# When rows are scattered to their experts, and who loads the first expert's weights

## The chip, the cores and the metric

The kernel runs on one core of a Trainium2 chip. The time is the device time of one execution in microseconds, smaller is better. Before the change it is 1706.23 us, the median of three runs (1705.69 to 1706.85).

The engines are PE (TensorE, matmuls; PEld is its weight load), DVE (VectorE), ACT (ScalarE), POOL (GpSimd) and SP, which here only issues DMAs. Each works through its own list of instructions in order and waits on semaphores for the others.

## The reference

Input `x` is 128 sequences of 64 rows of 128 values (8192 rows). Four layers follow, each added to `x` after a layer norm, with a gate:

```python
x = x + tanh(g_xattn[0]) * L0_xattn(layernorm(x), ctx, ctx)   # 16 heads of 8, score bias -decay*|i-j|
x = x + tanh(g_ffn[0])   * L0_ffn(layernorm(x))               # 8 experts, the best 2 for each row
x = x + tanh(g_xattn[1]) * L1_xattn(layernorm(x), ctx, ctx, mask)
x = x + tanh(g_ffn[1])   * L1_ffn(layernorm(x))               # quantised layers and a convolution

# L0_ffn: router, two largest of eight, their weights normalised
probs = softmax(ln(xf) @ router_w.T + router_b)
topw, topi = top_k(probs, 2)
topw = topw / sum(topw)
h = gelu(ln_e(xf) @ W1_e.T + B1_e); y_e = h @ W2_e.T + B2_e    # for each expert e
```

## The kernel before

The rows are 64 tiles of 128 (`NT` = 64). Three blocks run one after another, and at the end of each all engines wait for each other: `layer0`, `expert_groups`, `attention_ffn`.

`layer0` is a software pipeline over steps k = 0 to `STEPS`-1. In step k tile k is normalised (DVE, L534), tile k-2 gets its projections (PE, L302) and scores, tile k-3 gets its score bias and row maxima (DVE, L540 and L546) and the subtraction of the maxima, the shift (POOL, L788), tile k-4 its exponential (ACT, L450), tile k-5 is transposed (L332), tile k-6 multiplied with the values (L341) and divided (L550, L559), tile k-8 is added to `X` (L564) and its statistics taken (L568), and tile k-10 gets its router product (L360). `LX` to `LL` are these lags.

DVE then routes the tiles in eleven groups, `SIZES` = 8, 8, 8, 8, 8, 6, 6, 4, 4, 2, 2. `route(r, i)` is operation i of group r: 0 to 16 are the norm, 18 takes the router's product from PE, 19 to 31 find the two best experts, 32 is a scan over rows, 33 carries its end to the next group, PE then counts ranks across partitions, and 36 to 40 give the slot of each row (L674). Nearly every operation needs the result of the one before. A group has seven phases of six operations, phase p in step `LAST[r]` + 8 + p, so its slots come in phase 7; the operations of the groups that are under way take turns, j = 0 to 5. The sequence of DVE in a step is: score bias, layer norm, `rows(t)` for the tiles in `sent[k]`, routing, row maxima, division, sum to `X`, statistics.

`rows(t)` (L696) writes tile t, normalised, into buffer t % `XR` (8 buffers) and waits until that buffer's last scatter has landed. POOL does the shift of step k and then `scatter(t)` (L794) for the tiles in `sent[k]`: two indirect DMAs each, one for each of the row's two experts, into the table `rows_in` in HBM. `sent` gives one tile a step from step 23 on, two a step from step 56 on. Tiles 46 to 51 have their slots in step 66 and go in steps 67 to 69; the last, 62 and 63, in step 79. When the steps are over, DVE works out a table (L762 to L775) that says which of 39 row groups (512 rows) belongs to which expert: `owner` (L770) and `row_group` (L775). POOL waits for all scatters, and the block ends.

`expert_groups` runs over the 39 groups. SP loads for group t the weights of its expert (L865, 579 KB) and its rows (L867, 256 KB) into one of four buffers each. PE transposes the rows (L879), DVE scales them (L921), PE makes the hidden layer (L887), ACT its GELU (L911), PE the output (L894). PE's order is: transposes of group t, hidden of t-1, output of t-2. `attention_ffn` does the last two layers.

Of the kernel before, what the change touches and what calls it, by code (L numbers as in the profile page):

```python
# [31 lines left out]
G4 = 4  # L32
# [39 lines left out]
def build(nc, a, out):  # L72
    keep = ExitStack()
    with keep:
# [16 lines left out]
        with ExitStack() as ctx:  # L91
# [4 lines left out]
            row_group = held("row_group", [P, NGR], I32)  # L96
            prep = {"mask": held("maski", [P, S], I32), "W2": held("W2f", [P, FM, D])}
            layer0(nc, a, X, ident, gate, weight, slot, owner, row_group, att, ffn, prep, xs, ys)
            expert_groups(nc, a, ident, gate, owner, row_group, xs, ys, passed, att, ffn, prep)
# [3 lines left out]
def layer0(nc, a, X, ident, gate, weight, slot, owner, row_group, att, ffn, prep, xs, ys):  # L103

    with ExitStack() as ctx:
# [19 lines left out]
        ctxT = sb("ctxT", [P, T])  # L125
# [37 lines left out]
        XR = 8  # L163
# [42 lines left out]
        def raws_until(k):  # L206
            return sum(step_of(r, R_RAW) <= k for r in range(NR))

        def sels_until(k):
            return sum(step_of(r, R_SEL) <= k for r in range(NR))  # L210


        def route_job(k):
            return LO <= k < NT + LL or any(k == step_of(r, R_RANK) for r in range(NR))
# [12 lines left out]
        POOL_FILLS = 8 + 2 * len(keep)  # L227
        block = ctx.enter_context(nc.Block())
# [7 lines left out]
        def _(sp):  # L236
# [37 lines left out]
            sp.wait_ge(s["clear_out"], 16)  # L274

        @block.tensor
        def _(pe):
# [67 lines left out]
            def route(k):  # L345
# [15 lines left out]
                for r in range(NR):  # L361
                    if k == step_of(r, R_RANK):
# [120 lines left out]
        def _(dve):  # L483
# [86 lines left out]
            def route(r, i):  # L570
# [14 lines left out]
                elif i == 36 or i == 37:  # L585
                    dve.wait_ge(s["route_ps"], route_jobs(step_of(r, R_SEL) - 1))
# [184 lines left out]
            steps3[0] += 1  # L771
# [911 lines left out]
```

## Time and profile before

| | us |
|---|---|
| median of three runs | 1706.23 |
| profiled execution, its own time | 1699.43 |
| its span | 1697.8 |

The page of the profiled execution, in part:

```profile
PE 1530.3 (90%) x20035; PEld 1196.4 (70%) x20035; DVE 1183.3 (70%) x2972; ACT 973.6 (57%) x1855; POOL 694.6 (41%) x573
...
PE   5999999996499999958999999999999999999965
...
POOL 2335666777200000025765544445544444333300
PEclk9999999996699999978999999999999999999986
```

The first line is the busy time of each engine and its share of the span. The others cut the span into 40 slices of 42.4 us; a digit is the busy share in tenths, and `PEclk` is the clock that TensorE was granted, in tenths of the full one. `layer0` fills the first ten slices and a bit, `expert_groups` goes up to the seventeenth, and the rest is `attention_ffn`.

### The profile page before, as it was taken

What the parts mean: (1) busy time and instruction counts of PE and PEld (TensorE: products, weight loads), DVE (VectorE), ACT (ScalarE), POOL (GpSimd) and SP (SyncE); (2) the same over time, 40 slices, a digit from 0 to 9 for tenths busy, and PEclk for the clock granted to TensorE, in tenths of its full rate; (3) what the DMA queues carried; (4) which work ended last, traced back from release to release, by engine and by line L of the source; (5) the groups of instructions that cost most, each with busy time, mean ns of one, the idle gap of its engine ahead of it and who ended that gap; (6) DMA issues with size and microseconds to landing.
All of it is one profiled execution on the core that took longest, in us unless ns stands there. A gap on an engine that the chain in (4) does not pass through costs nothing.

```text
span 1697.8 us, 50196 instructions
## 1 busy us (share of the span) xinstructions
PE 1530.3 (90%) x20035; PEld 1196.4 (70%) x20035; DVE 1183.3 (70%) x2972; ACT 973.6 (57%) x1855; POOL 694.6 (41%) x573
## 2 busy tenths in 40 slices
PE   5999999996499999958999999999999999999965
PEld 3777777775277777746787777877777777787743
DVE  5788888898121221227789888888888888877775
ACT  3878787872233333314566666666666666666644
POOL 2335666777200000025765544445544444333300
PEclk9999999996699999978999999999999999999986
DMA  9999950011344445411100000000000000000000
GB/s 282 403 387 380 373 192 25 29 33 41 113 143 158 140 150 158 144 60 28 33 28 18 18 23 21 21 21 21 22 22 21 21 21 15 12 12 15 7 8 18
DMA packets 86884, 154.25 MB, mean 91 GB/s; under 512 B 10448, under 2 KB 33104, under 8 KB 86416
## 3 DMA queue, kind: packets, MB, share of 16 engines
q1 hardware_dynamic: 74352, 123.85, 21.8%
q0 software_dynamic: 11312, 27.02, 4.8%
q8 instruction: 153, 2.51, 0.6%
q10 hardware_dynamic: 1008, 0.40, 0.1%
q14 instruction: 59, 0.48, 0.1%
HBM read 57.64 MB, written 93.59 MB: 89 GB/s over the span
## 4 chain that ended last, share of the span: by engine, by line
PE 25%; DVE 12%; issue 9%; ACT 8%; POOL 1%; DMA 0%; ACTq 0%; DVEq 0%; POOLq 0%
PE L1psM L1171 7%; PE L1psY L1122 3%; PE L1psY L1129 3%; PE L1psY L1114 3%; ACT L1PT L1284 2%; DVE L1am L1530 2%; PE L1psS L1140 2%; PE L1psT L1163 2%; ACT L1hc L1301 2%; DVE L1hs L1525 1%; PE L1psF L1188 1%; PE L1psF L1196 1%; PE L1psT L1149 1%; ACT L1OT L1289 1%; ACT L1KT L1263 1%
## 5 line engine op out<-in xcount | busy, mean ns | idle before, releaser
L1601 POOL TENSOR_TENSOR L1sc<-L1sc,L1rden 128x1024 f32<-128x1024 f32 x64 | 138.9, 2170 | 283.0 <-DVE L1rden L1492 282.9
L911 ACT ACTIVATE GhT<-GpsH,Gwx 128x512 f32<-128x512 f32 x156 | 107.2, 687 | 187.9 <-PE GpsH L887 187.4
L927 DVE TENSOR_TENSOR Gyg<-GpsY,Gwx 128x512 f32<-128x512 f32 x39 | 27.0, 692 | 228.0 <-PE GpsY L894 228.0
L788 POOL TENSOR_TENSOR L0sc<-L0sc,L0top 128x1024 f32<-128x1024 f32 x64 | 121.6, 1900 | 149.4 <-DVE L0top L546 149.3
L1596 POOL TENSOR_TENSOR L1sc<-L1sc,L1top 128x1024 f32<-128x1024 f32 x64 | 121.9, 1904 | 131.1 <-DVE L1top L1483 131.0
L1313 ACT ACTIVATE L1z<-L1psF,L1nround,L1scl 128x512 f32<-128x512 f32 x51 | 39.7, 778 | 234.4 <-DVE L1scl L1538 234.4
L894 PEld LDWEIGHTS GpsY<-Gwx,GhT 128*128 128x128 f32 x1248 | 145.2, 192 | 17.7 <-issue 17.7
L1171 PE MATMUL L1psM<-L1WO,L1OT 128*128 128x128 f32 x1024 | 129.5, 280 | 31.2 <-DVE X L1544 31.1
L1122 PEld LDWEIGHTS L1psY<-L1xnT,L1WQ 128*128 128x128 f32 x1024 | 129.1, 193 | 30.8 <-ACT L1xnT L1258 17.2
L1114 PE MATMUL L1psY<-L1cx,L1WK 128*128 128x128 f32 x1024 | 137.3, 278 | 10.4 <-DMA L1cx<-in_ctxT 10.4
L894 PE MATMUL GpsY<-Gwx,GhT 128*128 128x128 f32 x1248 | 145.6, 275 | 0.0
L1171 PEld LDWEIGHTS L1psM<-L1WO,L1OT 128*128 128x128 f32 x1024 | 119.3, 192 | 37.0 <-issue 35.7
L1122 PE MATMUL L1psY<-L1xnT,L1WQ 128*128 128x128 f32 x1024 | 142.6, 283 | 0.0
L887 PE MATMUL GpsH<-GxT,Gwx 128*128 128x512 f32 x312 | 141.9, 598 | 0.0
L972 POOL DMA_DIRECT2D rows_out<-Gyg x39 | 21.1, 542 | 288.4 <-issue 288.4
L1611 POOL DMA_INDIRECT L1yr<-rows_out,slot x128 | 123.1, 962 | 37.4 <-issue 30.6
L794 POOL DMA_INDIRECT rows_in<-L0xr,slot x128 | 124.6, 973 | 33.5 <-issue 30.8
L1129 PE MATMUL L1psY<-L1WV,L1cx 128*64 128x512 f32 x512 | 126.2, 613 | 9.1 <-ACT L1QT L1268 9.1
L1114 PEld LDWEIGHTS L1psY<-L1cx,L1WK 128*128 128x128 f32 x1024 | 126.1, 194 | 10.7 <-DMA L1cx<-in_ctxT 10.6
L1263 ACT ACTIVATE L1KT<-L1psY 128x512 f32<-128x512 f32 x128 | 77.4, 605 | 69.0 <-PE L1psY L1114 67.7
L314 PE MATMUL L0psS<-L0KT,L0QT 32*64 32x256 f32 x1024 | 87.4, 410 | 14.8 <-ACT L0V L444 7.2
L1509 DVE SCALAR_TENSOR_TENSOR L1hc<-L1psF,F_taps,L1hc 128x504 f32<-128x504 f32 x60 | 44.5, 742 | 78.8 <-ACT L1hc L1301 78.7
(248 smaller groups left out, 3741.7 us busy)
## 6 DMA issues: line engine op xcount, KB each, us to landing
rows_in<-L0zero SPq DMA_DIRECT2D x1, 34560.0 KB, 95.6
rows_out<-L0zero SPq DMA_DIRECT2D x1, 34560.0 KB, 196.3
Gwx<-in_experts SPq DMA_DIRECT2D x39, 579.0 KB, 4.2
Gxg<-rows_in SPq DMA_DIRECT2D x39, 256.0 KB, 4.3
rows_out<-Gyg POOLq DMA_DIRECT2D x39, 256.0 KB, 4.3
L1cx<-in_ctxT SPq DMA_DIRECT2D x64, 64.0 KB, 1.8
out<-X SPq DMA_DIRECT2D x64, 64.0 KB, 1.7
L0ctxT<-in_ctxT SPq DMA_DIRECT2D x1, 2560.0 KB, 19.3
```

The source lines that it names most:

```text
L788: nc.gpsimd.tensor_tensor(sc[:, t % 4, :, :], sc[:, t % 4, :, :], top[:, t % 2, :].unsqueeze(2).broadcast_to([P, H, S]), ALU.subtract).the ...
L794: nc.gpsimd.indirect_dma_start(xs, bass.IndirectOffsetOnAxis(ap=slot[:, t, k:k + 1].bitcast(U32), axis=0), xr[:, t % XR, :], None).then_in ...
L887: mm(psH[:, m, :], wx[:, w, m * P:(m + 1) * P], xT[:, u, :], start=True, stop=True).then_inc(s["h_ps"], 1)
L894: last = mm(psY[:, u, i, :], hT[:, u, m, i * P:(i + 1) * P], wx[:, w, o2 + m * D:o2 + (m + 1) * D], start=(m == 0), stop=(m == FM - 1))
L911: nc.scalar.activation(hT[:, u, m, :], psH[:, m, :], ACT.Gelu, bias=wx[:, w, ob1 + m:ob1 + m + 1]).then_inc(s["h_ready"], 1)
L1114: last = mm(psY[:, c, i * P:(i + 1) * P], WK[:, j * P:(j + 1) * P], cx[:, t % CR, :], start=True, stop=True)
L1122: last = mm(psY[:, c, i * P:(i + 1) * P], WQ[:, j * P:(j + 1) * P], xnT[:, t % 2, :], start=True, stop=True)
L1129: last = mm(psY[64 * p:64 * p + 64, b, :], cx[:, t % CR, 64 * b:64 * b + 64], rhs, start=True, stop=True)
L1171: last = mm(psM[:, 1, :], OT[:, t % 2, i, :], WO[:, i, :], start=(i == 0), stop=(i == HP - 1))
L1596: nc.gpsimd.tensor_tensor(sc[:, t % SR, :, :], sc[:, t % SR, :, :], broad(top[:, t % 2, :]), ALU.subtract).then_inc(s["shifted"], 1)
L1601: nc.gpsimd.tensor_tensor(sc[:, t % SR, :, :], sc[:, t % SR, :, :], broad(rden[:, t % 2, :]), ALU.mult).then_inc(s["probs_ready"], 1)
L1611: nc.gpsimd.indirect_dma_start(yr[:, t % YR, k, :], None, ys, bass.IndirectOffsetOnAxis(ap=slot[:, t, k:k + 1].bitcast(U32), axis=0)).then ...
```

## The change

There are four edits, all in `layer0` and at the start of `expert_groups`.

Routing groups of four or two tiles (`FAST`) have five phases instead of seven: operations 0 to 11, 12 to 17, 18 to 33, 34 and 35, 36 to 40. Groups of eight or six keep theirs. The operations of a phase are spread over j = 0 to 5, so in phase 3 two or three of one group follow each other. `STEPS` falls from 83 to 80.

`sent` is made with a credit that grows by 1.25 a step (2.0 from step 67, 4.0 from step 72), is capped at 4, and pays 1 for each tile. Worked out, the lists hold:

| steps | tiles a step before | tiles a step after |
|---|---|---|
| 23 to 30 | 1, 1, 1, 1, 1, 1, 1, 1 | 4, 1, 1, 1, 1, 0, 0, 0 |
| 31 to 38, 39 to 46, 47 to 54 | the same | the same as 23 to 30 |
| 55 to 60 | 1, 2, 2, 2, 1, 0 | 4, 1, 1, 1, 1, 0 |
| 61 to 66 | 2, 2, 2, 0, 0, 0 | 3, 1, 2, 0, 0, 0 |
| 67 to 72 | 2, 2, 2, 0, 2, 2 | 4, 2, 2, 2, 0, 0 |
| 73 to 79 | 0, 0, 2, 2, 2, 0, 2 | 4, 0, 2, 0, 2, 0, 0 |

`XR` is 12 instead of 8.

The weights and rows of the first four groups are loaded at the end of `layer0`'s list on SP: the weights once `owner` is there and the projections are over (their buffer is that of `ctxT`, now called `stage`), the rows once every scatter has landed and `row_group` is there. In `expert_groups` SP skips these four.

```diff
@@ layer0
-        ctxT = sb("ctxT", [P, T])
+        ctxT = stage
-        XR = 8
+        XR = 12
-        R_RAW, R_RANK, R_SEL = 4, 6, 7
-        STEPS = NT + LO + R_SEL + 4
-
-        def step_of(r, phase):
-            return LAST[r] + LO + phase
+        SLOW = [range(6 * p, 6 * p + 6) for p in range(7)]
+        FAST = [range(0, 12), range(12, 18), range(18, 34), range(34, 36), range(36, 41)]
+        PHASES = [SLOW if SIZES[r] > 4 else FAST for r in range(NR)]
+
+        def phase_of(r, op):
+            return next(p for p, ops in enumerate(PHASES[r]) if op in ops) + 1
+
+        RAW, RANK, SEL = ([LAST[r] + LO + phase_of(r, op) for r in range(NR)] for op in (18, 35, 36))
+        STEPS = SEL[-1] + 4
@@
         sent = [[] for _ in range(STEPS)]
-        for r in range(NR):
-            for t in range(FIRST[r], LAST[r] + 1):
-                k = step_of(r, R_SEL) + 1
-                while len(sent[k]) >= (1 if k < 56 else 2) or any(sent[k + 1:]):
-                    k += 1
-                sent[k].append(t)
+        credit, waiting = 0.0, []
+        for k in range(STEPS):
+            for r in range(NR):
+                if SEL[r] + 1 == k:
+                    waiting.extend(range(FIRST[r], LAST[r] + 1))
+            credit = min(credit + (1.25 if k < NT + LS else 2.0 if k < NT + LO else 4.0), 4.0)
+            while waiting and credit >= 1.0:
+                sent[k].append(waiting.pop(0))
+                credit -= 1.0
@@ block.sync
             sp.wait_ge(s["clear_out"], 16)
+            wx, xg = expert_tiles(stage)
+            sp.wait_ge(s["qkv_ps"], NT)
+            sp.wait_ge(s["table_step"], OWNER_FOUND)
+            for t in range(4):
+                e = sp.value_load(owner[0:1, t:t + 1], min_val=0, max_val=E - 1)
+                sp.dma_start(wx[:, t:t + 1, :], a["experts"][bass.ds(e, 1), :, :].rearrange("e p f -> p e f")).then_inc(w_in[t], 16)
+            for w in range(XR):
+                sp.wait_ge(out[w], 32 * ((NT - w + XR - 1) // XR))
+            sp.wait_ge(s["table_step"], GROUPS_FOUND)
+            rows_in = xs.rearrange("(g p i) d -> g p (i d)", p=P, i=G4)
+            for t in range(4):
+                g = sp.value_load(row_group[0:1, t:t + 1], min_val=0, max_val=XGROUPS - 1)
+                sp.dma_start(xg[:, t:t + 1, :, :].rearrange("p o i d -> p o (i d)"),
+                             rows_in[bass.ds(g, 1), :, :].rearrange("g p f -> p g f")).then_inc(x_in0[t], 16)
@@ block.vector
             def routes(k, j):
                 for r in range(NR):
-                    phase = k - step_of(r, 0)
-                    if 1 <= phase <= R_SEL:
-                        route(r, 6 * (phase - 1) + j)
+                    phase = k - LAST[r] - LO - 1
+                    if 0 <= phase < len(PHASES[r]):
+                        ops = PHASES[r][phase]
+                        for i in ops:
+                            if (i - ops[0]) * 6 // len(ops) == j:
+                                route(r, i)
@@ expert_groups, block.sync
             def load(t, u, w, z8):
+                if isinstance(t, int) and t < 4:
+                    return
```

## Rows read from the trace of the kernel before

**Rows 1.** Table of stages: us, busy us (count) of each engine, granted clock, DMA share, GB/s.

```profile
140.00:310.00 170.00, 165.95 (x2329) 129.21 (x2322) 143.75 (x387) 136.20 (x301) 114.43 (x91) 1.00 0.61 215
...
411.00:436.00 25.00, 4.23 (x18) 3.78 (x18) 9.32 (x46) 1.45 (x3) 18.61 (x20) 0.50 0.16 51
...
436.00:455.00 19.00, 7.79 (x21) 4.30 (x22) 3.19 (x6) 3.90 (x5) 0.00 (x0) 0.57 0.54 183
```

**Rows 2.** Timeline of steps 34 and 35: start us, us, engine, line, instruction, [idle before].

```profile
202.29 1.90 POOL L788 TENSOR_TENSOR L0sc<-L0sc,L0top 128x1024 f32<-128x1024 f32 x1 [1.24 <-DVE L0top L546]
...
203.81 0.49 PE L302 MATMUL L0psQ<-L0ctxT,L0wk 128*128 128x128 f32 x2
...
205.09 0.34 DVE L534 TENSOR_SCALAR L0xn<-X,L0mean,L0rstd 128x128 f32<-128x128 f32 x1
...
208.65 1.06 ACT L450 ACTIVATE L0sc<-L0sc 128x1024 f32<-128x1024 f32 x1
...
209.43 0.49 PE L302 MATMUL L0psQ<-L0ctxT,L0wk 128*128 128x128 f32 x2
```

**Rows 3.** Timeline of steps 31 to 33: one shift on POOL, ACT's work two steps on.

```profile
184.44 1.90 POOL L788 TENSOR_TENSOR L0sc<-L0sc,L0top 128x1024 f32<-128x1024 f32 x1 [0.58 <-DVE L0top L546]
...
197.43 1.06 ACT L450 ACTIVATE L0sc<-L0sc 128x1024 f32<-128x1024 f32 x1
...
199.53 0.37 ACT L438 ACTIVATE L0QT<-L0psQ,L0bq 128x128 f32<-128x128 f32 x1 [1.04 <-PE L0psQ L308]
```

**Rows 4.** Timeline of steps 57 to 59, where POOL has two tiles in a step.

```profile
336.31 0.59 DVE L696 TENSOR_SCALAR L0xr<-X,L0mean,L0rstd 128x128 f32<-128x128 f32 x2
...
341.31 1.91 POOL L788 TENSOR_TENSOR L0sc<-L0sc,L0top 128x1024 f32<-128x1024 f32 x1
...
346.11 0.49 PE L302 MATMUL L0psQ<-L0ctxT,L0wk 128*128 128x128 f32 x2
...
347.67 2.58 DVE L534 TENSOR_SCALAR L0xn<-X,L0mean,L0rstd 128x128 f32<-128x128 f32 x1
...
348.25 1.91 POOL L788 TENSOR_TENSOR L0sc<-L0sc,L0top 128x1024 f32<-128x1024 f32 x1
...
351.99 0.49 PE L302 MATMUL L0psQ<-L0ctxT,L0wk 128*128 128x128 f32 x2
```

**Rows 5.** Timeline of step 66 and of the scatters behind it.

```profile
384.97 0.20 DVE L661 TENSOR_TENSOR L0first<-L0psR,L0first 128x48 f32<-128x48 f32 x1
...
386.06 1.22 DVE L546 TENSOR_REDUCE L0top<-L0sc 128x16 f32<-128x1024 f32 x1
...
389.84 0.98 POOL L794 DMA_INDIRECT rows_in<-L0xr,slot  x1 [0.58 <-DVE L0xr L696]
...
390.25 0.19 DVE L626 TENSOR_REDUCE L0m<-L0logits 128x4 f32<-128x32 f32 x1
...
390.47 0.19 DVE L628 SCALAR_TENSOR_TENSOR L0first<-L0logits,L0m 128x32 f32<-128x32 f32 x1
...
404.13 0.29 DVE L568 BATCH_NORM_STATS2 L0stats<-X 128x6 f32<-128x128 f32 x1
...
434.44 0.95 POOL L794 DMA_INDIRECT rows_in<-L0xr,slot  x1 [0.30 <-DMA rows_in<-L0xr,slot]
```

**Rows 6.** Timeline of the hand-over from the first block to the second.

```profile
419.97 0.27 DVE L770 TENSOR_SCALAR owner<-L0ownerf 128x39 int32<-128x39 f32 x1
...
439.58 1.28 ACT L911 ACT_TABLE_LOAD   x1 [17.50 <-PEq L105]
...
440.57 0.36 SPq L865 DMA_DIRECT2D Gwx<-in_experts  x1
...
441.72 0.34 SPq L867 DMA_DIRECT2D Gxg<-rows_in  x1
...
445.10 1.12 PE L879 MATMUL GpsX<-ident,Gxg 128*128 128x128 f32 x4 [29.09 <-DMA Gxg<-rows_in]
...
449.24 1.06 PE L887 MATMUL GpsH<-GxT,Gwx 128*128 128x512 f32 x1
```

More of the change, by code:

```diff
@@ L96, in build, with layer0 @@
             row_group = held("row_group", [P, NGR], I32)
+            stage = held("stage", [P, T])
+            w_in = [ctx.enter_context(nc.semaphore(f"w_in{w}")) for w in range(4)]
+            x_in = [ctx.enter_context(nc.semaphore(f"x_in{w}")) for w in range(4)]
             prep = {"mask": held("maski", [P, S], I32), "W2": held("W2f", [P, FM, D])}
-            layer0(nc, a, X, ident, gate, weight, slot, owner, row_group, att, ffn, prep, xs, ys)
-            expert_groups(nc, a, ident, gate, owner, row_group, xs, ys, passed, att, ffn, prep)
+            layer0(nc, a, X, ident, gate, weight, slot, owner, row_group, att, ffn, prep, xs, ys, stage, w_in, x_in)
+            expert_groups(nc, a, ident, gate, owner, row_group, xs, ys, passed, att, ffn, prep, stage, w_in, x_in)
         attention_ffn(nc, a, X, ident, gate, att, ffn, weight, slot, ys, out)
-def layer0(nc, a, X, ident, gate, weight, slot, owner, row_group, att, ffn, prep, xs, ys):
+def layer0(nc, a, X, ident, gate, weight, slot, owner, row_group, att, ffn, prep, xs, ys, stage, w_in, x_in0):
     with ExitStack() as ctx:
@@ L206, in raws_until @@
         def raws_until(k):
-            return sum(step_of(r, R_RAW) <= k for r in range(NR))
+            return sum(RAW[r] <= k for r in range(NR))
         def sels_until(k):
-            return sum(step_of(r, R_SEL) <= k for r in range(NR))
+            return sum(SEL[r] <= k for r in range(NR))
         def route_job(k):
-            return LO <= k < NT + LL or any(k == step_of(r, R_RANK) for r in range(NR))
+            return LO <= k < NT + LL or k in RANK
         def route_jobs(k):
@@ L361, in route @@
                 for r in range(NR):
-                    if k == step_of(r, R_RANK):
+                    if k == RANK[r]:
                         n = SIZES[r]
@@ L615, in route @@
                 elif i == 18:
-                    dve.wait_ge(s["route_ps"], route_jobs(step_of(r, R_RAW) - 1))
+                    dve.wait_ge(s["route_ps"], route_jobs(RAW[r] - 1))
                     c = raw_at + 64 * (r % 2)
@@ L771, in _ @@
             steps3[0] += 1
+            assert steps3[0] == OWNER_FOUND
             link(vec.tensor_tensor(past[:], past[:], groups[:].unsqueeze(1).broadcast_to([P, NGR, E]), ALU.mult))
@@ L824, in _, with expert_tiles, expert_groups @@
             for w in range(XR):
-                pool.wait_ge(out[w], 32 * (NT // XR))
-def expert_groups(nc, a, ident, gate, owner, row_group, xs, ys, passed, att, ffn, prep):
+                pool.wait_ge(out[w], 32 * ((NT - w + XR - 1) // XR))
+def expert_tiles(stage):
+    n = 4 * EXW
+    return (stage[:, 0:n].rearrange("p (w f) -> p w f", w=4),
+            stage[:, n:n + 4 * G4 * D].rearrange("p (w i d) -> p w i d", w=4, i=G4))
+def expert_groups(nc, a, ident, gate, owner, row_group, xs, ys, passed, att, ffn, prep, stage, w_in, x_in):
     with ExitStack() as ctx:
@@ L837, in expert_groups @@
         W = G4 * P
-        wx = sb("wx", [P, 4, EXW])
-        xg = sb("xg", [P, 4, G4, D])
+        wx, xg = expert_tiles(stage)
         xT = sb("xT", [P, 2, W])
@@ L846, in expert_groups @@
         s = {n: sem(n) for n in ["x_ps", "xT_ready", "h_ps", "h_ready", "y_ps", "y_ready"]}
-        w_in = [sem(f"w_in{w}") for w in range(4)]
-        x_in = [sem(f"x_in{w}") for w in range(4)]
         y_out = [sem(f"y_out{u}") for u in range(2)]
```

4 lines of the change are left out of this document (3 added, 1 removed).

## The prediction

> **What bounds the kernel now.** I read the page first. PE is the busiest engine, but the line of 40 slices shows holes in which its granted clock falls as well: at the tenth and eleventh slice, and about the seventeenth. The change touches only what lies before and inside the first hole, so everything after some 460 us should move as a block. The table of stages says what limits each stretch [rows 1]. From 140 to 310 us PE is busy 165.95 of 170 us at the full clock (its 2.4 GHz level), so the first pipeline is PE's. Its matmul L302 starts at 203.81 and again at 209.43: one tile in 5.62 us [rows 2]. From 411 to 436 us PE is busy 4.23 of 25 us, and POOL 18.61 us. That is POOL's run of scatters: the first starts at 389.84, the last at 434.44, every one 1.26 us after the last with hardly an exception [rows 5]. So the end of the first block is set by how many scatters are left at 389.84 (tiles 46 to 63: 18 tiles, 36 DMAs) and by when the first may start.
>
> In step k POOL does the shift of tile k-3 (1.90 us) and then the scatters of that step. The shift of step 31 starts at 184.44 [rows 3]. A step with two tiles cost POOL 348.25 - 341.31 = 6.94 us where nothing made it wait [rows 4]; a tile is two scatters, 2.53 us, so a step with one tile costs 4.4 us.
>
> **Part 1, who is sent when.** The new list isn't even. Credit goes on growing while nothing waits, up to 4, so when a routing group of eight is ready (steps 23, 31, 39, 47, 55) four tiles go in one step, then one in each of the next four steps, then none in three. Before, it was one in each step. The burst step costs POOL 6.94 + 2 x 2.53 = 12.0 us against a period of 5.6. The twelve row buffers carry this without a wait for a buffer: a burst writes buffers whose last tile was sent at least eight steps earlier.
>
> What is queued behind the burst on POOL is the next shift. I work it out for step 31. DVE now writes four rows ahead of its reduction L546 where it wrote one. Two rows take 0.59 us [rows 4], and L534, the same instruction on the same shape, takes 0.34 for one [rows 2], so a further row is 0.25 us, and the shift starts 0.75 us later, at 185.2. POOL is then free at 197.2, and the next shift ends at 199.1. Its exponential on ACT started at 197.43, and after it ACT waited 1.04 us for PE [rows 3]. The exponential is thus 1.7 to 1.8 us late against a slack of 1.04. About 0.8 us reaches PE, which has no idle time to give it back.
>
> The shifts after it are late by 1.2 us less each step (4.4 against 5.6): about 5, 4, 2.8 and 1.6 us, and their exponentials are in time. But a shift that is late by 1 to 4 us falls on another part of DVE's step. L534 takes 0.34 us, and took 2.58 us when it met the shift of 348.25, ending as that shift did [rows 2, 4]. I expect one such hold of up to 1.9 us in a burst. DVE idles 0.5 to 1 us a step, 26 of 170 us in 30 steps [rows 1], so part of it is absorbed. What came through to PE in the like case of before is small: with two tiles in each of steps 56 to 58, one PE period went from 5.62 to 351.99 - 346.11 = 5.88 us [rows 2, 4]. I take 0.3 us a burst, bounds 0 and 2.
>
> The Trainium skill ("SBUF — State Buffer", section "SBUF: two separate sides") says more than the row: any DVE instruction with two SBUF inputs or in a two-port mode, and the GpSimd instruction that it meets, exclude each other for the whole instruction. By that rule most routing operations would be held too, and the sum of this part would be some 16 us, as in rival (b).
>
> Sum: 5 bursts x (0.8 + 0.3) = 5.5 us, bounds 0 (all absorbed) and 16. The two-tile steps 56 to 58 go, and with them 0.3 us. Steps 61 to 63 send six tiles as before, in another order, and end POOL's work at the same time: nothing. Part 1 is +5.2 us.
>
> **Part 2, the tail.** No tile above 45 can go before step 67 in either version, since the group 46 to 51 has its slots in step 66 in both. The 18 tiles are still 36 scatters in one queue: (434.44 - 389.84)/35 = 1.274, times 36 = 45.9 us [rows 5]. Slots that are found sooner don't shorten that; they could only lengthen it, if POOL ran dry. DVE's operations of one group depend on each other: alone they follow every 0.22 us (390.25 to 390.47), while two groups in turn gave ten in 386.06 - 384.97 = 1.09 us, one every 0.11 [rows 5]. The new phases put up to 16 operations of one group behind each other, three at a time between those of another. Step 72 has 5 + 16 + 12 of them: per sixth 0.11 + (0.11 + 0.37) + (0.11 + 0.22) = 0.92, in all 5.5 us. Counted so, steps 66, 68 and 70 lengthen by 2.5, 1.2 and 2.9 us, and step 67 loses 0.7. The last statistics (404.13 [rows 5]) then come at 410, the rows of tile 56 at 415.6, and POOL gets to tile 56 after 20 scatters, at 389.8 + 2.5 + 25.5 = 417.8. It does not run dry, by 2 us; for the tiles behind it the margin is larger. Nothing is won, nothing lost.
>
> But step 66 sits ahead of the first scatter. Its ten routing operations took 1.09 us; now there are 5 and 16. That is 6 x 0.22 + 10 x 0.22 = 3.5 us, 2.4 more, and the rows of tile 46 and the first scatter (389.84) move by as much, and with them the end of the tail. Bounds 0.5 and 3.5, since part may hide behind PE. Six more operations in step 64 cost 1.2 us, but the shift behind them (at 378) waited for POOL and not for DVE: nothing. Part 2 is +2.4 us.
>
> **Part 3, the loads.** SP waits for the owners (L770, 419.97) and issues four weight loads under the tail. The first pair of loads of before was landed within 445.10 - 440.57 = 4.5 us, so these are done by 430 [rows 6]. The tail hides them; without it they would cost 4 x 1.15 us, the distance of two issues (440.57 to 441.72). The four row loads come after the last scatter has landed, at some 437 (call it E, with 439.58 the first instruction of the new block). Before, PE's first transposes were at 445.10, and the first hidden matmuls at 449.24, behind the second group's transposes, which waited for their rows [rows 6]. Now SP reads an index and issues at E+0.9, +2.05, +3.2, +4.35, and only then reaches the end of the block, at E+4.7; the other engines wait for it there. With the same 2.6 us to change blocks, PE starts at E+7.3 = 444.3, but with everything landed: two sets of transposes of 1.1 us at half clock, L921 0.8, hidden matmuls at 446.8. Gain 2.4 us, bounds 1 and 4.5. It is less than eight loads suggest, as four of them now stand ahead of the barrier. The granted clock is 0.50 (the 1.2 GHz level) in the tail and 0.57 in the mean from 436 to 455 us [rows 1]; I leave its return as it was.
>
> **Sum:** +5.2 + 2.4 - 2.4 = +5.2 us. The profiled execution took 1699.43 us (its span 1697.8 and 1.6 around it), which would become 1704.6; the median of the three runs is 1706.23. The differences are microseconds of one stage, so I add them to the median: 1711.4.
>
> **Rivals.**
> (a) The bursts are absorbed. For it: six tiles in three steps cost PE 0.26 us [rows 4]. Against it: there the lateness grew by 1.3 us a step, here by 6.4 at once, over a slack of 5.5: from the end of the shift at 204.19 to its exponential at 208.65, and 1.04 [rows 2, 3]. Then 0 - 0.3 + 2.4 - 2.4: 1705.9.
> (b) A chain of holds. Each late shift stops DVE at the first instruction that shares its way to SBUF. Three a burst are 5.7 us, less four steps x 0.8 of DVE's idle time, 2.5 us; with the 0.8, 5 x 3.3 = 16.5, less 0.3, and parts 2 and 3 cancel: 1722.4. Against it: of the shifts at 341 and 348 us only single instructions were held, and PE lost 0.26 us.
> (c) Faster, by the hand-over. It decides if SP's four issues overlap with the other engines' way to the barrier, so that the hidden matmuls come 4.5 us sooner, and if the bursts are absorbed and PE hides step 66 down to 0.5 us: -0.3 + 0.5 - 4.5, 1701.9. For it: the waits for rows at the start go for certain. Against it: the four issues lie on the way to the barrier.
> (d) The change doesn't do what it says. It doesn't: rows aren't sent evenly, and the tail keeps its 36 scatters. That is in the forecast. If the old pace held in spite of the list, (a) is what remains.
>
> **How the numbers follow.** About 0.2%, 3.4 us, is what a measurement of this kernel can tell from no change. Forecast 0.50 (its own range 1708 to 1716; 0.08 of it within 0.2%), (a) 0.22, (b) 0.13, (c) 0.15, of which 0.02 within 0.2%. Faster 0.13; same 0.08 + 0.22 + 0.02 = 0.32; slower 0.42 + 0.13 = 0.55. The range leaves out the lower half of (c) and the upper part of (b): 1702 to 1720.
>
> **What would show it.** In the trace after: eight scatters in a row near 141, 187, 234, 281 and 328 us, the next shift 12 us behind the one before, ACT's L450 waiting for POOL, and a period of L302 of over 6 us in each of five places; L534 or a routing operation of over 1.5 us after each burst. The first scatter of the tail near 397.5 instead of 389.84, 36 of them without a gap until 443, the weight loads inside that stretch, four row loads behind it, and PE's first hidden matmuls some 10 us after E. It is wrong if L302 keeps 5.62 us with the bursts there (then (a)), if POOL runs dry before tile 56 (add that gap), or if the hand-over from the last landing to the first hidden matmul keeps its 12 us.

## The result and the profile after

The changed kernel takes 1718.39 us (median of 20 executions, 1705.70 to 1726.96); the kernel before, in the same rounds, 1706.78 us (20, 1703.76 to 1711.59). The ratio is 1.0054, with a 95% interval of 1.0033 to 1.0075: 9 us slower, 6 to 13. The 20 times of the changed kernel have a hole in the middle: eight lie from 1705.70 to 1711.70, twelve from 1716.63 to 1726.96. The times of before have none. The granted clock, averaged over an execution, goes with the groups: 0.953 to 0.959 in the eight (0.956 in the mean), 0.945 to 0.954 in the twelve (0.948). The profiled execution took 1720.31 us (span 1718.7) and is one of the twelve. That of before took 1699.43 us, 4.3 us under the fastest of its 20, so a difference against it comes out larger than one of medians. Four executions of the experiments below, at 1814.13 and 8273.78 us (before), 2607.28 (e3_loads) and 3979.74 (e5_no55), are of a slow state and stand in no median below and no ratio.

From the page of after (busy times; busy tenths in 40 slices, here of 43.0 us):

```profile
PE 1559.2 (91%) x20035; PEld 1219.7 (71%) x20035; DVE 1190.6 (69%) x2972; ACT 972.0 (57%) x1855; POOL 694.3 (40%) x573
...
PEclk9999999956599999997999999999999999999986
```

PE is 28.9 us busier with the same 20035 matmuls, and the ninth slice of the clock has a 5 where it had a 9. The table of stages of after (us, busy us (count) of PE, PEld, DVE, ACT, POOL, granted clock, DMA share, GB/s) places that:

```profile
140.00:310.00 170.00, 165.41 (x2292) 127.24 (x2289) 150.44 (x379) 134.09 (x295) 118.36 (x94) 1.00 0.61 216
...
322.00:337.00 15.00, 14.61 (x216) 11.54 (x213) 13.52 (x42) 12.65 (x29) 9.05 (x9) 1.00 0.10 33
337.00:345.00 8.00, 6.54 (x78) 4.78 (x77) 5.55 (x14) 5.45 (x11) 7.31 (x6) 0.84 0.09 27
345.00:355.00 10.00, 10.00 (x81) 7.76 (x80) 5.17 (x12) 4.56 (x11) 8.70 (x8) 0.50 0.11 34
355.00:365.00 10.00, 10.00 (x79) 7.69 (x80) 4.92 (x18) 4.53 (x10) 1.95 (x2) 0.50 0.02 7
365.00:375.00 10.00, 10.00 (x80) 7.75 (x80) 5.43 (x16) 4.53 (x10) 3.09 (x3) 0.50 0.01 2
```

In the first row DVE is 6.7 us busier than in the like row of [rows 1], and PE is not: what the bursts take from DVE hardly reaches PE. From some 340 us on the granted clock is 0.50, its 1.2 GHz level, for more than 30 us, with PE busy all the time.

The timeline of after around the burst of step 31 (start us, us, engine, line, instruction, [idle before]); L818 is the shift, L475 the exponential, L357 PE's transposes of it, L327 the projection (L788, L450, L332, L302 before):

```profile
186.78 1.90 POOL L818 TENSOR_TENSOR L0sc<-L0sc,L0top 128x1024 f32<-128x1024 f32 x1 [4.01 <-DVE L0top L571]
...
198.68 1.91 POOL L818 TENSOR_TENSOR L0sc<-L0sc,L0top 128x1024 f32<-128x1024 f32 x1
...
200.63 1.06 ACT L475 ACTIVATE L0sc<-L0sc 128x1024 f32<-128x1024 f32 x1 [1.52 <-POOL L0sc L818]
...
201.74 1.09 PE L357 MATMUL L0psP<-ident,L0sc 128*128 128x128 f32 x8 [0.35 <-ACT L0sc L475]
```

and around the burst of step 55:

```profile
325.67 1.90 POOL L818 TENSOR_TENSOR L0sc<-L0sc,L0top 128x1024 f32<-128x1024 f32 x1 [4.59 <-DVE L0top L571]
...
337.57 1.91 POOL L818 TENSOR_TENSOR L0sc<-L0sc,L0top 128x1024 f32<-128x1024 f32 x1
...
337.69 1.22 DVE L565 TENSOR_TENSOR L0sc<-L0psS,L0bias 128x1024 f32<-128x1024 f32 x1
...
338.83 0.74 DVE L559 TENSOR_SCALAR L0xn<-X,L0mean,L0rstd 128x128 f32<-128x128 f32 x1
...
339.52 1.06 ACT L475 ACTIVATE L0sc<-L0sc 128x1024 f32<-128x1024 f32 x1 [2.62 <-POOL L0sc L818]
...
340.63 1.09 PE L357 MATMUL L0psP<-ident,L0sc 128*128 128x128 f32 x8 [1.46 <-ACT L0sc L475]
...
346.35 0.80 PE L327 MATMUL L0psQ<-stage,L0wk 128*128 128x128 f32 x2
```

The two shifts of a burst are 11.9 us apart in both places. At step 31 PE waits 0.35 us for the late exponential, at step 55 it waits 1.46 us, and after that the same projection takes 0.80 us instead of 0.49.

What DVE does ahead of the first of these shifts differs (L724 writes the four tiles, L571 is the reduction that the shift waits for). At step 31:

```profile
184.46 1.11 DVE L724 TENSOR_SCALAR L0xr<-X,L0mean,L0rstd 128x128 f32<-128x128 f32 x4
185.49 1.21 DVE L571 TENSOR_REDUCE L0top<-L0sc 128x16 f32<-128x1024 f32 x1
```

and at step 55:

```profile
322.26 1.11 DVE L724 TENSOR_SCALAR L0xr<-X,L0mean,L0rstd 128x128 f32<-128x128 f32 x4
323.28 0.17 DVE L631 TENSOR_SCALAR L0rv<-L0rv 128x6 f32<-128x6 f32 x1
...
324.37 1.22 DVE L571 TENSOR_REDUCE L0top<-L0sc 128x16 f32<-128x1024 f32 x1
```

Six routing operations of the group of six stand between them at step 55 (323.28 to 324.29). In steps 23, 31, 39 and 47 no group is in a phase: the groups of eight end theirs one step earlier.

Step 66 and the tail in after (L571 is the row maximum, L724 the writing of rows, L824 a scatter):

```profile
402.35 0.20 DVE L686 TENSOR_TENSOR L0first<-L0psR,L0first 128x48 f32<-128x48 f32 x1
...
406.05 1.22 DVE L571 TENSOR_REDUCE L0top<-L0sc 128x16 f32<-128x1024 f32 x1
...
409.60 0.98 POOL L824 DMA_INDIRECT rows_in<-L0xr,slot  x1 [0.36 <-DVE L0xr L724]
...
433.61 0.96 POOL L824 DMA_INDIRECT rows_in<-L0xr,slot  x1 [0.30 <-issue]
...
438.66 1.14 DVE L724 TENSOR_SCALAR L0xr<-X,L0mean,L0rstd 128x128 f32<-128x128 f32 x4 [0.28 <-issue]
...
439.28 0.95 POOL L824 DMA_INDIRECT rows_in<-L0xr,slot  x1 [4.71 <-DVE L0xr L724]
...
458.34 0.96 POOL L824 DMA_INDIRECT rows_in<-L0xr,slot  x1 [0.30 <-issue]
```

The routing operations of step 66 took 402.35 to 406.05, 3.7 us (1.09 in [rows 5]). The first scatter of the tail is at 409.60 (389.84 before), and the 36 are not without a gap: POOL runs dry at 433.61, just ahead of tile 56, until DVE has written its rows. The hand-over in after:

```profile
450.29 3.71 SPq L291 DMA_DIRECT2D stage<-in_experts  x4
...
461.90 4.11 SPq L298 DMA_DIRECT2D stage<-rows_in  x4
...
466.46 1.09 PE L915 MATMUL GpsX<-ident,stage 128*128 128x128 f32 x4 [19.15 <-PEq L108]
...
469.43 1.92 PE L923 MATMUL GpsH<-GxT,stage 128*128 128x512 f32 x2
```

The weights are issued under the tail, the rows behind it, and the first hidden matmuls come 11.1 us after the last scatter (14.8 before, [rows 5, 6]).

From five marks of such timelines each execution can be cut into stages: the start of the projection of tiles 20, 56 and 63, the last 36 scatters, the first hidden matmul. "After again" is a second profiled execution of the changed kernel, told below; the other names are those of the experiments. All in us:

| | before | after | after again | even | even, long phases | no 55 | only 55 |
|---|---|---|---|---|---|---|---|
| tile 20 starts at | 130.32 | 131.22 | 136.08 | 130.42 | 131.45 | 131.92 | 132.89 |
| tile 20 to 56 | 204.09 | 206.34 | 206.27 | 204.11 | 205.44 | 207.72 | 205.30 |
| tile 56 to 63 | 40.19 | 57.17 | 41.88 | 39.80 | 39.77 | 39.75 | 41.89 |
| tile 63 to the first of the 36 | 15.24 | 14.87 | 15.89 | 14.63 | 12.02 | 14.62 | 15.91 |
| first to last of the 36 | 44.60 | 48.74 | 48.71 | 48.56 | 47.45 | 48.79 | 48.72 |
| last scatter to hidden | 14.80 | 11.09 | 11.34 | 11.76 | 10.69 | 11.31 | 11.19 |
| hidden to the end of the span | 1248.56 | 1249.27 | 1250.43 | 1248.12 | 1251.38 | 1248.49 | 1250.50 |

The first row varies by some 6 us from execution to execution ahead of everything that the change touches, so of single executions the stages are compared and not the spans. Three columns hold single periods that are 0.9 to 1.4 us longer than the others (of "tile 20 to 56" in "even, long phases", "no 55" and "only 55"); they come at other places in other executions, each with the clock at 0.50 for 3.4 us. Against before, after is 2.2 + 17.0 - 0.4 + 4.1 - 3.7 us, and 1.6 us at the two ends: 20.9 us, the difference of the spans. The medians differ by 11.6 us.

### The profile page after: what moved, and what is told of

It reads as the page before. It is cut to its first block, busy times and chain, and to the rows that moved or that the text cites. A ratio compares the mean times of both kernels' runs of the same rounds, so it can differ in the third digit from the quotient of the medians.

```text
span 1718.7 us, 50195 instructions
## 1 busy us (share of the span) xinstructions
PE 1559.2 (91%) x20035; PEld 1219.7 (71%) x20035; DVE 1190.6 (69%) x2972; ACT 972.0 (57%) x1855; POOL 694.3 (40%) x573
## 4 chain that ended last, share of the span: by engine, by line
PE 24%; DVE 12%; issue 9%; ACT 8%; POOL 1%; DMA 1%; ACTq 0%; DVEq 0%; POOLq 0%
PE L1psM L1207 6%; PE L1psY L1158 3%; PE L1psY L1150 3%; PE L1psY L1165 3%; ACT L1PT L1320 2%; DVE L1am L1566 2%; PE L1psS L1176 2%; PE L1psT L1199 2%; ACT L1hc L1337 1%; PE L1psF L1224 1%; DVE L1hs L1561 1%; PE L1psF L1232 1%; PE L1psT L1185 1%; ACT L1OT L1325 1%; ACT L1KT L1299 1%
## 5 line engine op out<-in xcount | busy, mean ns | idle before, releaser
L947 ACT ACTIVATE GhT<-GpsH,stage 128x512 f32<-128x512 f32 x156 | 107.2, 687 | 180.4 <-PE GpsH L923 179.9
L818 POOL TENSOR_TENSOR L0sc<-L0sc,L0top 128x1024 f32<-128x1024 f32 x64 | 121.9, 1904 | 167.6 <-DVE L0top L571 167.2
L963 DVE TENSOR_TENSOR Gyg<-GpsY,stage 128x512 f32<-128x512 f32 x39 | 27.0, 691 | 228.0 <-PE GpsY L930 228.0
L930 PEld LDWEIGHTS GpsY<-stage,GhT 128*128 128x128 f32 x1248 | 145.3, 192 | 17.7 <-issue 17.7
L930 PE MATMUL GpsY<-stage,GhT 128*128 128x128 f32 x1248 | 145.6, 275 | 0.0
L923 PE MATMUL GpsH<-GxT,stage 128*128 128x512 f32 x312 | 141.7, 597 | 0.0
L824 POOL DMA_INDIRECT rows_in<-L0xr,slot x128 | 123.9, 968 | 39.6 <-issue 32.5
L1647 POOL DMA_INDIRECT L1yr<-rows_out,slot x128 | 123.2, 962 | 37.5 <-issue 24.1
L339 PE MATMUL L0psS<-L0KT,L0QT 32*64 32x256 f32 x1024 | 91.5, 428 | 13.8 <-ACT L0V L469 7.8
```

The lines of the kernel that those rows point to most:

```text
L818: nc.gpsimd.tensor_tensor(sc[:, t % 4, :, :], sc[:, t % 4, :, :], top[:, t % 2, :].unsqueeze(2).broadcast_to([P, H, S]), ALU.subtract).the ...
L824: nc.gpsimd.indirect_dma_start(xs, bass.IndirectOffsetOnAxis(ap=slot[:, t, k:k + 1].bitcast(U32), axis=0), xr[:, t % XR, :], None).then_in ...
L923: mm(psH[:, m, :], wx[:, w, m * P:(m + 1) * P], xT[:, u, :], start=True, stop=True).then_inc(s["h_ps"], 1)
L930: last = mm(psY[:, u, i, :], hT[:, u, m, i * P:(i + 1) * P], wx[:, w, o2 + m * D:o2 + (m + 1) * D], start=(m == 0), stop=(m == FM - 1))
L947: nc.scalar.activation(hT[:, u, m, :], psH[:, m, :], ACT.Gelu, bias=wx[:, w, ob1 + m:ob1 + m + 1]).then_inc(s["h_ready"], 1)
L1647: nc.gpsimd.indirect_dma_start(yr[:, t % YR, k, :], None, ys, bass.IndirectOffsetOnAxis(ap=slot[:, t, k:k + 1].bitcast(U32), axis=0)).then ...
```

## The experiments

Theory T: the lateness behind a burst costs PE little by itself; behind step 55 it makes PE wait 1.5 us, and the clock that falls after that is the loss; short phases cost a little more and the loads give a few microseconds back. Rivals: the short phases or the early loads carry the loss, all bursts carry it alike, or the clock falls there anyway.

**One part at a time.** e1_even is the changed kernel with an even sending:

```diff
             credit = min(credit + (1.25 if k < NT + LS else 2.0 if k < NT + LO else 4.0), 4.0)
+            credit = min(credit, 2.0 if k < NT + LS else 4.0)
```

> The changed kernel, but the credit is capped at 2 up to step 66, so that no step sends more than two tiles. Theory A (the four-tile step 55 makes PE wait for an exponential, and with that wait the granted clock falls for some 35 us): no fall between 330 and 390 us, PE's period stays at 5.6 us up to step 65, the first scatter of the tail comes near 392 instead of 409.6, and the time is that of before within 3 us, some 10 us under the changed kernel's usual 1718. Theory B (the short phases or the loads bring the fall, not the bursts): the fall is there all the same and the time stays at 1715 to 1720.

Measured: 1704.69 us against 1706.85, ratio 0.9988 (0.9973 to 1.0003). No period of L327 behind a step with scatters is long, and the last L327 starts at 374.33 (374.60 before). With the sending spread evenly the loss is gone, though the short phases are still there (as are the early loads, which give some of their price back).

e2_bursts is the kernel before with that part alone:

```diff
-        XR = 8
+        XR = 12
@@ sent
+            credit = min(credit + (1.25 if k < NT + LS else 2.0 if k < NT + LO else 4.0), 4.0)
```

> The kernel before with twelve row buffers and the credit rule for sending alone: seven phases for all groups, no early loads. Theory A: a wait of PE of 0.5 us in steps 24, 32, 40, 48 and a larger one in step 57, in more than half of the executions followed by the half clock for 35 us; the time is 1707 + 3 without the fall and 1707 + 15 to 20 with it. Theory B: 1707 + 3 in every execution.

Measured: 1721.77 us against 1706.85, ratio 1.0075 (1.0032 to 1.0117), seven executions from 1707.88 to 1729.85. Its profiled execution has periods of 8.86, 10.68, 9.76, 9.76 and 6.92 us from 339 us on, as after has, and its tail has no gap: 44.39 us for the 36 scatters.

e3_loads is the kernel before with the early loads alone, weights and rows:

```diff
+            sp.wait_ge(s["table_step"], OWNER_FOUND)
+            for t in range(4):
+                e = sp.value_load(owner[0:1, t:t + 1], min_val=0, max_val=E - 1)
+                sp.dma_start(wx[:, t:t + 1, :], a["experts"][bass.ds(e, 1), :, :].rearrange("e p f -> p e f")).then_inc(w_in[t], 16)
...
```

> The kernel before with the early loads alone (eight row buffers, seven phases, the old sending). From the two traces: from the last scatter to the first hidden matmuls 11.1 us instead of 14.8, so 3.7 us under before, 1703. Theory B: some us slower than before, with a fall of the clock before step 66.

Measured: 1702.99 us against 1706.85, ratio 0.9985 (0.9967 to 1.0003); 10.7 us from the last scatter to the first hidden matmul. The stage gained 4.1 us in the profiled execution, and the medians differ by 3.9, the ratio says 2.6. For the time the interval just includes no change; the gain is shown by the stage.

e4_phases is the kernel before with the five-step phases alone:

```diff
-        R_RAW, R_RANK, R_SEL = 4, 6, 7
+        FAST = [range(0, 12), range(12, 18), range(18, 34), range(34, 36), range(36, 41)]
+        PHASES = [SLOW if SIZES[r] > 4 else FAST for r in range(NR)]
```

> The kernel before with five phases for the groups of four and two alone (old sending rule, eight buffers, no early loads). My count: step 66 is 2.4 us longer and the first scatter as much later, and POOL runs dry before tile 56 by up to 4 us: 2.4 to 6.5 us over before, 1709 to 1713. Theory B: the fall of the clock before step 66 is here.

Measured: 1711.15 us against 1706.85, ratio 1.0018 (1.0003 to 1.0033). The 36 scatters take 48.84 us, with gaps, and the stage ahead of them 20.30 us, 5.1 over before, where 2.4 were expected for it. The three parts alone are +0.75%, +0.18% and -0.15%; their sum of 0.78% lies just outside the interval of the whole (0.33% to 0.75%), and the interval of the first part alone is as wide as its size.

**Which burst.** e5_no55 keeps the bursts of steps 23, 31, 39 and 47, e10_only55 keeps that of step 55 alone (the second line):

```diff
+            credit = min(credit, 2.0 if 52 <= k < NT + LS else 4.0)
...
+            credit = min(credit, 2.0 if k < 52 else 4.0)
```

> The changed kernel with its bursts in steps 23, 31, 39 and 47 kept and only the one in step 55 spread (credit capped at 2 from step 52 to 66). Theory A1 (PE's wait of 1.5 us in step 57 is what is followed by the half clock; the waits of 0.5 to 0.8 us behind the other bursts are not): the fall is gone in nearly all executions, and the time is the even kernel's plus 4 x 0.5 us, 1706 to 1708. Theory A2 (the fall comes from the repeated waits, which add up): it still comes, later or earlier, in half of the executions, median over 1712.

> The changed kernel with the bursts of steps 23, 31, 39 and 47 spread and only that of step 55 kept: the counterpart of the kernel without step 55's burst. Theory A1 (the one wait of PE of 1.5 us in step 57 is enough): the half clock comes in about half of the executions as in the changed kernel, median 1712 to 1720. Theory A2 (it needs the four bursts before): the fall is rare, median 1704 to 1707.

Measured: e5_no55 1704.74 (nine executions, 1703.93 to 1713.08) against 1708.5, ratio 0.9997 (0.9975 to 1.0020); e10_only55 1711.17 against 1705.01, ratio 1.0042 (1.0016 to 1.0068), and three of its ten executions lie at 1718.0 to 1719.3, with a mean clock of 0.945 to 0.950, the others at 1713.2 and below, with 0.956 to 0.958. Its median lies between the ranges of both theories (1712 to 1720, 1704 to 1707). Four bursts with PE waits of up to 0.6 us, with short phases and early loads, leave the time where it was; one burst costs 0.42%, where all five cost 0.54%. The profiled execution of e10_only55 (1708.08 us) has the wait, and its clock stays at its 2.4 GHz level:

```profile
337.00:345.00 8.00, 6.52 (x87) 5.03 (x91) 6.13 (x18) 5.35 (x12) 7.10 (x6) 1.00 0.11 35
345.00:355.00 10.00, 9.86 (x144) 7.79 (x136) 9.76 (x28) 7.37 (x18) 8.71 (x8) 1.00 0.09 28
```

So the wait is not always followed by the fall.

**The same kernel twice more.** The two groups of times ask whether the executions differ in this place. e11_look and e12_look are the changed kernel, unedited.

> The changed kernel as it is, one more profiled execution. Its times lie in two groups, 1705.7 to 1711.7 and 1716.6 to 1727 us. If the groups are executions without and with the fall of the granted clock behind the burst of step 55, an execution of the lower group has PE's wait of about 1.5 us for the exponential near 340 us and then the clock at 1.00 from 345 to 375 us; one of the upper group has 0.50 there. The rival, that PE always loses the clock there and the groups come from elsewhere, has 0.50 in both.

> The same kernel once more, with the same expectation: wait near 340 us of 1.4 to 1.7 us either way; clock 1.00 from 345 to 375 us if its time is under 1712 us, 0.50 if it is over 1716 us.

Measured: 1712.26 and 1710.62 us, with 1705.17 for the kernel before on that chip. 1712.26 lies between the two groups and just over the 1712 of the expectation; tile 20 starts 4.9 us later in it than in after. The windows of e11_look (columns as above) and its wait on PE:

```profile
337.00:345.00 8.00, 6.84 (x92) 5.19 (x91) 7.45 (x19) 4.30 (x11) 6.59 (x7) 1.00 0.13 43
345.00:355.00 10.00, 9.41 (x135) 7.56 (x135) 8.30 (x17) 8.88 (x21) 8.71 (x8) 1.00 0.11 34
355.00:365.00 10.00, 9.73 (x145) 7.67 (x148) 9.61 (x35) 7.36 (x19) 6.25 (x5) 1.00 0.07 21
```

```profile
344.31 1.06 ACT L475 ACTIVATE L0sc<-L0sc 128x1024 f32<-128x1024 f32 x1 [2.62 <-POOL L0sc L818]
...
345.42 0.77 PE L357 MATMUL L0psP<-ident,L0sc 128*128 128x128 f32 x5 [1.45 <-ACT L0sc L475]
```

The same instructions, the same wait to 0.01 us, and no fall. Column "after again" is this execution: it differs from after by 15.3 us from tile 56 to 63 and by -1.0 in the next row, 14.3 us for the fall, and the means of the two groups of times (1708.8 and 1721.8) differ by 13.0. The rival that the clock always falls there is out. In e12_look the expected wait is not there: the clock had been at half for 3.4 us ahead of it (0.63 from 337 to 341 us), PE was late itself, and had 0.1 us of idle time before its transposes at 346.63; the clock was back at 1.00 from 345 us. So e12_look doesn't test the question.

Such short falls, of 3.4 us and with one period of 6.97 us or so, stand in eight of the fourteen profiled executions between 120 us and the last projection, and need no wait of this kind. Falls of more than 20 us in that stretch stand in three: after and e2_bursts (37.5 us, from 1.8 to 1.9 us behind the end of a wait of 1.46 or 1.47 us) and e7_wait30 (below). Of the five executions in which PE waited over 1.4 us there, three have the long fall and two, e11_look and e10_only55, have none; of the nine others none has it.

**The wait by itself.** e6_wait15 and e7_wait30 are the kernel before with POOL held up once, in step 44, by 14 or 17 fills of a scratch buffer ahead of the shift (the scratch buffer's own line is left out):

```diff
             for k in range(STEPS):
+                if k == 44:
+                    for i in range(17):
+                        fill(pad[:], 0.0)
```

> The kernel before with 14 writes of a scratch tile on POOL ahead of the shift in step 44, some 8.4 us of POOL's time, and nothing else: one late shift, so that PE waits once, for 1 to 2 us. Theory A1: the granted clock falls for about 35 us behind that wait in a good part of the executions; in those the time is 15 us over before, in the others 1.5 us. Theory C (the fall in the changed kernel needs the state of the drain that follows it, not the wait): every execution within 2 us of before.

> As the last, with 17 writes, some 10.2 us of POOL, so that PE waits once for about 3 us. Theory A1: the fall comes in more of the executions than with 14, the time is before + 3 + 15 us. Theory C: before + 3 us in every execution.

Measured: e6_wait15 1711.67 against 1708.5, ratio 1.0010 (0.9993 to 1.0027), with one PE wait of 1.2 us and a clock of 1.00 in every window from 260 to 311 us; this profiled execution, 1716.32 us, is the slowest of the ten. e7_wait30 1718.40, ratio 1.0048 (1.0020 to 1.0076), six of ten executions at 1716.8 to 1728.0. The waits of e7_wait30 (engine, line, what it waited for: us in total, times, longest) and its windows:

```profile
PE L0psP L333 <- ACT L0sc L451: 3.0, 1, 3.0
```

```profile
275.00:282.00 7.00, 5.41 (x51) 4.28 (x52) 2.90 (x9) 5.48 (x11) 6.04 (x6) 0.60 0.09 29
282.00:290.00 8.00, 8.00 (x68) 6.55 (x67) 3.45 (x6) 3.95 (x10) 6.94 (x6) 0.50 0.09 27
290.00:297.00 7.00, 7.00 (x46) 5.08 (x45) 4.24 (x14) 1.81 (x5) 0.96 (x1) 0.50 0.06 19
297.00:304.00 7.00, 7.00 (x115) 5.58 (x113) 5.02 (x15) 5.46 (x14) 3.84 (x3) 1.00 0.07 22
```

One wait of 3.0 us, where only POOL was held up, and the clock is at half for some 20 us behind it: the periods of PE there are 11.82, 9.76 and 6.92 us, 11.7 more than three ordinary ones, of which 3.0 are the wait. That is the mechanism of T made by hand, far from any burst, in one profiled execution; by their times six of the ten have it. The fills, 9.93 us of POOL, are part of the same edit, but the 14 of e6_wait15, 8.18 us, gave no fall with a wait of 1.2 us. Whether a wait of 1.2 us is ever followed by one isn't known: nine of those ten executions were not profiled.

**Short phases, and a better version.** e9_even_loads is e1_even with seven phases for all groups (and as many steps as before); e8_fours has besides groups of four in place of the 6, 6, 4, 4 (the last two lines):

```diff
+            credit = min(credit, 2.0 if k < NT + LS else 4.0)
-        PHASES = [SLOW if SIZES[r] > 4 else FAST for r in range(NR)]
+        PHASES = [SLOW for r in range(NR)]
...
-        SIZES = [8] * 5 + [6, 6, 4, 4, 2, 2]
+        SIZES = [8] * 5 + [4] * 5 + [2, 2]
```

> The even kernel (credit capped at 2 before step 67, early loads) with seven phases for every group, groups of 8, 6, 4, 2 as they were. Against the even kernel it prices the short phases, against the kernel with fours it prices the smaller groups. My theory of the phases: the gap of 4.1 us ahead of tile 56 on POOL goes and so do the 3 us by which the shift of step 66 came late: 1704.7 - 4 to 7 = 1698 to 1701. Rival (the phases cost nothing net, since slots are found sooner): 1704 to 1705.

> A version meant to be better than both: the early loads, seven phases for every group (none of the long steps 66 and 72), the credit capped at 2 before step 67, and routing groups 8 x 5, 4 x 5, 2, 2 instead of 8 x 5, 6, 6, 4, 4, 2, 2, so that tiles 46 and 47 can be sent before step 67 and the tail has 32 scatters instead of 36. Loads -3.5, four scatters -5, POOL free earlier at step 64: 1706.9 - 8 = 1699. If more routing operations in steps 44 to 66 hold PE up, it is 1705 or more.

Measured: e9_even_loads 1698.80 against 1705.01, ratio 0.9964 (0.9947 to 0.9981); e8_fours 1696.93 against 1708.5, ratio 0.9935 (0.9911 to 0.9959, four executions), the best of all ratios here. In e8_fours 47 tiles are sent before the tail, so 34 scatters are left where 32 were expected. e1_even and e9_even_loads ran on different chips, each beside the kernel before, so their ratios are compared: the short phases cost 0.24 of a per cent, 4 us, but the two intervals overlap. e4_phases, 0.18 of a per cent, says the same. The time of e9_even_loads is the expected one, its reason only in part: the stage of step 66 is shorter, but POOL still runs dry before tile 56.

Where they cost is seen in the windows of e1_even, from ten us before its first tail scatter (388.96) on:

```profile
378.96:388.96 10.00, 6.29 (x76) 5.28 (x74) 9.16 (x35) 3.90 (x6) 5.79 (x5) 0.95 0.07 21
388.96:398.96 10.00, 9.88 (x92) 9.14 (x91) 4.66 (x26) 3.38 (x4) 7.71 (x8) 0.50 0.15 48
```

and in the same two of e8_fours (389.39):

```profile
379.39:389.39 10.00, 8.39 (x129) 6.92 (x127) 9.48 (x35) 6.58 (x13) 7.79 (x7) 1.00 0.09 30
389.39:399.39 10.00, 8.79 (x136) 7.74 (x132) 8.76 (x59) 3.99 (x6) 7.75 (x8) 1.00 0.14 48
```

With DVE's chain in step 66 PE has only 6.29 us of work in ten, the clock is at 0.50 in the next ten, and in these DVE waits for PE (4.66 us busy instead of 8.76). It is the same in all seven profiled executions with short phases: 0.50 for the first ten us of the tail, and 48.6 to 48.8 us for the last 36 scatters. Of the seven with long phases four have a clock of 0.93 to 1.00 in the first ten us of the tail and 44.4 to 44.8 us for the 36 scatters (the kernel before, e2_bursts, e3_loads, e8_fours); the other three, e9_even_loads, e6_wait15 and e7_wait30, have 0.50 there and 47.5, 48.1 and 48.2 us, with POOL dry for 3.1 to 3.9 us. So how long POOL runs dry goes with the clock at the head of the tail, in all fourteen; which of the two brings the other was not tried; in the executions profiled the short phases had the low clock each time, the long ones in three of seven.

## Why the prediction was right and wrong

**The forecast.** 1711.4 us in a range of 1702 to 1720; the median came out at 1718.39, on the forecast side (slower) and near the upper end. By the ratio the change costs 9 us, where 5.2 were forecast. Executions without the fall average 1708.8, those with it 1721.8; the forecast lies at the slow end of the first group (up to 1711.70), the median in the second. That the median lies in the range is in part luck: the upper end came from rival (b), a chain of holds, and the fall of the clock that carried the median there is in no term and in no rival.

**Part 1, the bursts.** Right: eight scatters in a row near 141, 187, 234, 281 and 328 us, the next shift 12 us behind (11.9), ACT waiting for POOL five times. Of the first four bursts the size was off by half: 1.1 us each was forecast, and tile 20 to 56 is 2.2 us longer, 0.55 each. PE's wait was 0.35 us at step 31, not 0.8. The second term, a hold of DVE by a late shift, was too small for DVE and too large for PE. From 140 to 310 us seven operations of DVE are held, 11.2 us in all, and none in the kernel before: L559 once for 2.25 and three times for 1.10 us instead of 0.34, and a routing operation of 128x8 three times for 2.5 us instead of 0.17, as here:

```profile
202.48 2.50 DVE L639 SCALAR_TENSOR_TENSOR L0rstd<-L0rv,L0rstd 128x8 f32<-128x8 f32 x1
203.03 1.91 POOL L818 TENSOR_TENSOR L0sc<-L0sc,L0top 128x1024 f32<-128x1024 f32 x1
```

Both end together, at 204.98 and 204.94. At step 55 L559 took 0.74 us and ended as the shift did (339.57 and 339.48). The holds come to 3.1 us in each of the second to fourth burst, where the prediction took one hold of up to 1.9; but none of it reaches PE, which never waited over 0.15 us for DVE in these 170 us. Its four waits there are for ACT, 0.56 and three times 0.35 or 0.36 us.

The Trainium skill's rule ("SBUF — State Buffer", section "SBUF: two separate sides"), that a GpSimd operation and a DVE operation with two SBUF inputs or in a two-port mode keep each other out for the whole instruction, agrees with L639, which has two SBUF inputs, and with L565, which reads one input from PSUM and kept its 1.22 us beside the shift of 337.57. L559 fits it if it runs in a two-port mode, which no row shows. Rival (b) counted three holds a burst, 5.7 us, where there are two, 3.1 us; and what it took to be left over beyond DVE's idle time never came to PE.

What failed is, first, the working "for step 31" taken for all five. At step 55 ACT waited 2.62 us for the shift where 1.7 was forecast (1.52 at step 31), and PE waited 1.46 us, not 0.8. The difference of the two steps is 1.10 us on ACT and 1.11 on PE, and the six routing operations that only step 55 has ahead of its reduction make that reduction 1.08 us later (2.11 us behind L724's start and not 1.03). The numbers fit; no run took the operations away. Second, the sum had no term for the clock: "I leave its return as it was" was said of the tail, and for the pipeline nothing, since [rows 1] show 1.00. This is the term that mattered. It is 14.3 us where it falls due (after against after again), and it falls due in 12 of 20 executions, counted by their times. It isn't shown why the same wait is followed by it in one execution and not in another, nor whether the earlier bursts make it likelier: 3 of 10 in e10_only55, where there are none, against 12 of 20 is too little to say.

**"Steps 61 to 63 ... nothing".** Wrong, in the favourable direction. [Rows 4] show POOL with two tiles in a step, and the trace of before has three more such shifts, at 364.70, 371.63 and 378.54, each starting as POOL comes free, as this one:

```profile
371.63 1.91 POOL L788 TENSOR_TENSOR L0sc<-L0sc,L0top 128x1024 f32<-128x1024 f32 x1
```

In e9_even_loads POOL has idle time ahead of most of the shifts there, as of this one:

```profile
370.17 1.90 POOL L819 TENSOR_TENSOR L0sc<-L0sc,L0top 128x1024 f32<-128x1024 f32 x1 [1.95 <-DVE L0top L572]
```

From tile 56 to the first tail scatter before takes 55.43 us and e9_even_loads 51.79: 3.6 us that an even sending gives and the burst of step 55 takes back. In after again it takes 57.77 us and in "no 55", which has the short phases too, 54.37: the burst of step 55 costs 3.4 us there even without the fall.

**Part 2, the tail.** Step 66 was forecast at 3.5 us for its routing and +2.4: it took 3.7, and the stage up to the first scatter is 2.6 us longer in e1_even than in e9_even_loads. Right, size and place (e4_phases, with the old sending, lost 5.1 us there). "It does not run dry, by 2 us" was wrong: dry for 4.4 us (5.67 less 1.26, at 433.61), right at tile 56, which the prediction had named as the place. The forecast sum for the phases counted DVE's operations alone and let DVE start each step on time. But PE ran at 0.50, DVE waited for it for 8.5 us in seven waits between 409.6 and 441 us, and the rows of tile 56 were written at 438.66, 29.1 us after the first scatter and not 23.3 (415.6 less 389.8 + 2.5 in the prediction).

**Part 3, the loads.** -2.4 forecast (bounds 1 and 4.5), 3.5 to 4.1 measured (11.09 to 11.34, and 10.67 in e3_loads, against 14.80). The mis-sized term is the change of blocks: 2.6 us were added after SP's last issue. In after, SP's last issue ends at 466.0 and PE starts at 466.46; the other engines had been waiting, and SP's end came last. (From PE's start to the hidden matmuls the prediction's items, two transposes of 1.1 and 0.8, make 3.0 us, and its 446.8 counts 2.5; 2.97 were measured.) Rival (c) had this overlap right, and its other two conditions wrong.

**The ledger.** Forecast +5.2 + 2.4 - 2.4. In an execution without the fall (after again against before): +2.2 for four bursts, +2.3 from tile 56 to the tail (step 55 +3.4, step 66 +2.6, even sending -3.6), +4.1 for the dry queue (a term of the clock too), -3.5 for the loads: +5.1, close to 5.2 by errors that cancel, the dry queue against half-sized bursts and the steps of POOL. With the fall +14.3 more. By the times an execution of the lower group is only 1.5 us over the mean of before (1708.8 against 1707.3). The ledger compares two single executions, and that of before is a fast one; three of the seven profiled executions with long phases have 2.9 to 3.6 us of the +4.1 too. What the change costs without the fall is thus not known to better than a few microseconds; the larger part of the loss goes with the fall, some 13 us in 12 of 20 executions.

## What to carry to other kernels

A step on a side engine that makes a saturated PE wait has two prices, the wait and what the granted clock may do behind it. For waits as long as the ones here, 1.46 to 3.0 us, give the second a chance and a price of its own, read from a stretch at half clock. Work out a burst for every place where it lands: six small operations ahead of a reduction, 1.1 us, account for the difference between a wait of 0.35 and one of 1.46 us. Holds of a side engine that has idle time need not reach PE. And spread work evenly over the queue that has to keep up: the same tiles sent evenly, long phases and early loads took 0.4% off. Smaller routing groups came out 0.3% better still, with overlapping intervals, so that isn't shown.

## What was not expected of the hardware

- The granted clock fell to its half level in a stretch in which PE was busy over 97% before: behind one wait of 1.46 us, for more than 30 us, in some executions of the same program and not in others (0.50 and 1.00 from 345 to 365 us, with waits of 1.46 and 1.45 us). Behind a wait of 3.0 us it fell for some 20 us. Short falls of 3.4 us came without any such wait.
- At half clock PE stayed 10.00 of 10 us busy and was not at once given the full clock back (0.50 from 345 to 375 us).
- A DVE operation on 128x8 elements took 2.50 us instead of 0.17 beside POOL's shift, and seven such holds, 11.2 us, never made PE wait.
- Four weight loads and the scatters of the tail ran beside each other: each scatter kept its 0.95 or 0.96 us on POOL (450.77 to 458.34 in after).
